# GpSimd forms every second product of a selective scan, and rows of B and C are spread over the partitions by transfers

## The edit

GpSimd, not VectorE, forms the product of du with B in the odd steps, between the sum of the step before and its own work on the even step. B and C of a batch are copied once to SBUF (bc_rows) and stored to a scratch tensor in DRAM; from there transfers issued by ScalarE spread one row over 128 partitions, for B in odd steps (b_sb, one buffer) and for C in all steps (c_sb, two buffers). PE spreads only B of the even steps, and ScalarE's copies of C are gone. The PSUM bank that holds the projection is freed by ScalarE's copy of the rows.

```diff
@@ -176,6 +176,7 @@
 
     x2_dram = nc.dram_tensor("x2_scratch", (B, S, D), fp32, kind="Internal").ap()
     x_t = x.rearrange("b (t p) d -> b p t d", p=P)
+    rows_dram = nc.dram_tensor("rows_scratch", (2 * NS, S), fp32, kind="Internal").ap()
     x2_t = x2_dram.rearrange("b (t p) d -> b p t d", p=P)
     out_t = out.rearrange("b (t p) d -> b p t d", p=P)
     ctx_t = ctxT.rearrange("b (c p) l -> b p c l", p=P)
@@ -274,7 +275,8 @@
             tanh_c, u = dA[0], dA[1]
             expx, onep, logp = ring0, ring1, dA[0]
             c_sb = sb("c_sb", [P, 2, S])
-            dtlow = sb("dtlow", [RANK, S])
+            b_sb = sb("b_sb", [P, S])
+            dtlow, bc_rows = b_sb[0:RANK, :], b_sb[2 * RANK:2 * RANK + 2 * NS, :]
             bc_parts = sb("bc_parts", [3 * 2 * NS, S], bf16)
             bc_rest = c_sb[0:3 * 2 * NS, 0, :]
             bc_mid = c_sb[0:3 * 2 * NS, 1, 0:S // 2].bitcast(bf16)
...
@@ -357,11 +359,14 @@
             inv_copied = signal("inv_copied", TWOS, credit=True)
             av_done = signal("av_done", UNITS)
             out_ready = signal("out_ready", TWOS, credit=True)
-            b_spread = signal("b_spread", NS)
-            c_spread = signal("c_spread", NS)
-            c_copied = signal("c_copied", NS, credit=True)
+            b_spread = signal("b_spread", NS // 2)
+            rows_ready = signal("rows_ready", 1, credit=True)
+            rows_stored = signal("rows_stored", 16)
+            c_loaded = [signal(f"c_loaded{k}", 16 * NS // 2) for k in range(2)]
             decay_ready = signal("decay_ready", 2 * NS)
-            fed = signal("fed", NS)
+            fed = signal("fed", NS // 2)
+            b_loaded = signal("b_loaded", 16 * NS // 2)
+            pool_fed = signal("pool_fed", NS // 2)
             scanned = signal("scanned", NS)
             weighed = signal("weighed", NS)
             summed = signal("summed", 16 * NS)
...
@@ -395,7 +401,7 @@
                     sc_uses.append(q_uses(g + 1)[k // 2])
             sc_uses += [("inp", 0, (inp_evac, 1, 1)), ("inp", 1, (inp_evac, 2, 1)),
                         ("in", 0, (in_evac, 1, 1)), ("in", 1, (in_evac, 2, 1)), ("wo", 0, (x1_ready, 1, 0)),
-                        ("xp", 0, (bc_read, 1, 1)), ("wo", 1, (x1_ready, 2, 0)), ("dt", 0, (dt_evac, 1, 1)),
+                        ("xp", 0, (rows_ready, 1, 1)), ("wo", 1, (x1_ready, 2, 0)), ("dt", 0, (dt_evac, 1, 1)),
                         ("wo", 2, (x1_ready, 3, 0)), ("dt", 1, (dt_evac, 2, 1))]
             assert len(sc_uses) % 2 == 0
             sc_place = {(kind, n): at for at, (kind, n, _) in enumerate(sc_uses)}
...
@@ -755,18 +762,16 @@
                             score(i, n)
                         if 4 <= n <= UNITS + 2 and n % 2 == 0:
                             spread_inverse(i, n // 2 - 2)
-                        if s >= 0 and not scanning:
+                        if s >= 0 and not scanning and s % 2 == 0:
                             if s == 0:
                                 pe.wait_ge(*bc_ready(i, 1))
-                            pe.wait_ge(*(c_copied(i, s) if s else c_copied.before(i, NS)))
+                            else:
+                                pe.wait_ge(*fed(i, s // 2))
                             spread(s).then_inc(b_spread.sem, 1)
                         if 2 <= n <= UNITS + 1:
                             transpose_probs(i, n - 2, (0,))
                         if 3 <= n <= UNITS + 2:
                             values(i, n - 3)
-                        if scanning:
-                            pe.wait_ge(*fed(i, s + 1))
-                            spread(NS + s).then_inc(c_spread.sem, 1)
                         if 2 <= n <= UNITS + 1:
                             transpose_probs(i, n - 2, (1,))
                         if n in (0, 1) and not first:
...
@@ -859,11 +864,26 @@
                         act.wait_ge(*out_ready(i, p))
                     copy(rT[:, :, :].rearrange("p a q -> p (a q)"), tr_bank("inv", p)[:, 0:2 * P]).then_inc(inv_copied.sem, 1)
 
-                def c_copy(i, s):
-                    act.wait_ge(*c_spread(i, s + 1))
+                def store_rows(b):
+                    act.wait_ge(*rows_ready(b, 1))
+                    act.sem_inc(row_issued, 1)
+                    act.dma_start(rows_dram, bc_rows).then_inc(rows_stored.sem, 16)
+
+                def load_b(i, s):
+                    if s == 1:
+                        act.wait_ge(*rows_stored(i, 16))
+                    else:
+                        act.wait_ge(*pool_fed(i, s // 2))
+                    act.sem_inc(row_issued, 1)
+                    act.dma_start(b_sb[:, :], rows_dram[s].partition_broadcast(P)).then_inc(b_loaded.sem, 16)
+
+                def load_c(i, s):
+                    if s == 0:
+                        act.wait_ge(*bc_ready(i, 1))
                     if s >= 2:
                         act.wait_ge(*weighed(i, s - 1))
-                    copy(c_sb[:, s % 2, :], BC[:, :]).then_inc(c_copied.sem, 1)
+                    act.sem_inc(row_issued, 1)
+                    act.dma_start(c_sb[:, s % 2, :], rows_dram[NS + s].partition_broadcast(P)).then_inc(c_loaded[s % 2].sem, 16)
 
                 def normalise(o, src):
                     for t in range(NT):
@@ -920,7 +940,10 @@
                         last.then_inc(comp_ready.sem, 1)
                     if n == UNITS + 9:
                         act.wait_ge(*xp_done(b, 1))
-                        copy(dtlow[:, :], sc_slot("xp", 0)[6 * NS:6 * NS + RANK, 0, :]).then_inc(dtlow_ready.sem, 1)
+                        copy(dtlow, sc_slot("xp", 0)[6 * NS:6 * NS + RANK, 0, :]).then_inc(dtlow_ready.sem, 1)
+                        act.wait_ge(*bc_read(b, 1))
+                        copy(bc_rows, sc_slot("xp", 0)[0:2 * NS, 0, :]).then_inc(rows_ready.sem, 1)
+                        store_rows(b)
                     if n in (UNITS + 10, UNITS + 12):
                         k = (n - UNITS - 10) // 2
                         act.wait_ge(*dt_done(b, k + 1))
@@ -963,8 +986,10 @@
                     for n in range(FIRST, LAST + 1):
                         s, scanning = STEP_AT.get(n, (-1, 0))
                         front(i, n, first)
-                        if n - 1 in STEP_AT and STEP_AT[n - 1][1]:
-                            c_copy(i, STEP_AT[n - 1][0])
+                        if s >= 0 and not scanning:
+                            if s % 2 == 0:
+                                load_b(i, s + 1)
+                            load_c(i, s)
                         if s >= 0:
                             j = 2 * s + scanning
                             for h in (j,) if j < 2 else (2, 3) if j == 2 else (j + 1,):
@@ -1081,7 +1106,7 @@
 
                 def feed(i, s):
 
-                    dve.wait_ge(*b_spread(i, s + 1))
+                    dve.wait_ge(*b_spread(i, s // 2 + 1))
                     if s == 0:
                         dve.wait_ge(*sp_step(i, 5))
                     if s >= 3:
@@ -1092,7 +1117,10 @@
                 def scan(i, s):
 
                     dve.wait_ge(*decay_ready(i, 2 * s + 2))
-                    dve.wait_ge(*fed(i, s + 1))
+                    if s % 2 == 0:
+                        dve.wait_ge(*fed(i, s // 2 + 1))
+                    else:
+                        dve.wait_ge(*pool_fed(i, s // 2 + 1))
                     r = ring[s % 3]
                     V.tensor_tensor_scan(r, dA[s % 2][:, :, :].rearrange("p m l -> p (m l)"), r, 0.0, ALU.mult, ALU.add)\
                         .then_inc(scanned.sem, 1)
...
@@ -1257,7 +1285,7 @@
                             invert(i, n // 2 - 1)
                         if s >= 0 and scanning:
                             scan(i, s)
-                        elif s >= 0:
+                        elif s >= 0 and s % 2 == 0:
                             feed(i, s)
                         if n == FIRST + 2 and not first:
                             gate(i)
@@ -1309,11 +1337,21 @@
                     pool.wait_ge(*done(i, 1))
                     G.tensor_tensor(shift[:, 0:width], mean[:, 0:width], rstd[:, 0:width], ALU.mult).then_inc(done.sem, 1)
 
+                def feed(i, s):
+                    if s == 1:
+                        pool.wait_ge(*sp_step(i, 5))
+                    else:
+                        pool.wait_ge(*summed(i, 16 * (s - 2)))
+                    pool.wait_ge(*b_loaded(i, 16 * (s // 2 + 1)))
+                    G.tensor_tensor(by_rows(ring[s % 3]), du[:, :, :], b_sb[:, :].unsqueeze(1).broadcast_to([P, NI, S]), ALU.mult)\
+                        .then_inc(pool_fed.sem, 1)
+
                 def turn(i, last_turn):
                     for s in range(NS):
-
+                        if s % 2 == 0:
+                            feed(i, s + 1)
                         pool.wait_ge(*scanned(i, s + 1))
-                        pool.wait_ge(*c_copied(i, s + 1))
+                        pool.wait_ge(*c_loaded[s % 2](i, 16 * (s // 2 + 1)))
```

(12 more changed lines are left out.)

## What the kernel has to compute

```python
# B_=4, L=512, d_inner=512, d_state=16
x_dbl = jnp.einsum('bdl,ed->bel', x, x_proj_w)
dt_low, Bm, Cm = jnp.split(x_dbl, [dt_rank, dt_rank + d_state], axis=1)
dt = jax.nn.softplus(einsum('brl,dr->bdl', dt_low, dt_proj_w) + dt_proj_b[None, :, None])
A = -jnp.exp(A_log)
def step(state, inp):              # over the 512 tokens
    d, b, c, u = inp
    dA = jnp.exp(d[..., None] * A)
    state = state * dA + (d * u)[..., None] * b[:, None, :]
    y = jnp.einsum('bdn,bn->bd', state, c)
    return (state, y)
```

## Baseline

| what | value |
|---|---|
| median of 3 runs | 1334.79 us (1329.8 to 1340.65) |
| profiled execution, its own time | 1329.63 us |
| its span, from first to last instruction | 1327.8 us |
| PE busy in the span | 1045.8 us (79%) |
| VectorE (DVE) busy | 1006.4 us (76%) |
| ScalarE (ACT) busy | 746.5 us (56%) |
| GpSimd (POOL) busy | 472.7 us (36%) |
| mean granted clock of PE, as a share | 0.914 |

### Profiler output for the unedited kernel

One profiled execution on the slowest core, in us unless ns is written; L12 is line 12 of the kernel. 1 busy time (PEld: TensorE's weight loads), 2 busy tenths in 40 slices (PEclk: granted clock), 3 DMA queues, 4 the chain that ended last, 5 costly groups with the idle time before them and its releaser, 6 DMA issues. The chain is left out here.

```text
span 1327.8 us, 16178 instructions
## 1 busy us (share of the span) xinstructions
PE 1045.8 (79%) x5469; PEld 574.1 (43%) x5490; DVE 1006.4 (76%) x1006; ACT 746.5 (56%) x1495; POOL 472.7 (36%) x187
## 2 busy tenths in 40 slices
PE   6469887986889799588878967888942278999997
PEld 3135454533445454344555424555421133444443
DVE  2599898567989866798996679889898699544344
ACT  3478686437768754677776267778302143444442
POOL 0035454302555530165454004555565235101010
PEclk9679998997899899889989997999985589999999
DMA  9025554400855460075545206555700510202020
GB/s 305 1 47 109 106 120 94 113 0 16 191 104 103 96 143 2 8 167 105 114 88 127 76 8 147 116 111 104 195 20 32 192 41 0 96 1 95 0 95 32
DMA packets 35241, 116.86 MB, mean 88 GB/s; under 512 B 6352, under 2 KB 7120, under 8 KB 25952
## 3 DMA queue, kind: packets, MB, share of 16 engines
q0 software_dynamic: 9216, 67.11, 25.4%
q1 hardware_dynamic: 25952, 48.80, 10.9%
HBM read 36.21 MB, written 8.39 MB: 34 GB/s over the span
## 5 line engine op out<-in xcount | busy, mean ns | idle before, releaser
L1317 POOL TENSOR_TENSOR ring<-ring,c_sb 128x2048 f32<-128x2048 f32 x44 | 199.5, 4534 | 288.8 <-DVE ring L1097 262.3
L564 PE MATMUL SC<-k_sb,queries 128*128 128x512 f32 (+3 forms) x512 | 189.5, 481 | 25.5 <-ACT queries L806 15.9
L1097 DVE TENSOR_TENSOR_SCAN ring<-dA,ring 128x2048 f32<-128x2048 f32 x44 | 197.1, 4480 | 2.5 <-ACT dA L842 2.5
L842 ACT ACTIVATE dA<-dt,A 128x511 f32<-128x511 f32 x256 | 170.5, 722 | 5.4 <-DVE dA L1178 5.3
L830 ACT ACTIVATE probs<-SC,nmax 128x128 f32<-128x128 f32 (+3 forms) x256 | 132.6, 527 | 42.9 <-DVE nmax L1065 42.7
L604 PE MATMUL AV<-probsT,v_sb 128*64 128x128 f32 x1280 | 103.1, 292 | 60.9 <-DVE heads_out L1079 60.2
L806 ACT ACTIVATE probsT<-TR 128x512 f32<-128x512 f32 (+1 forms) x192 | 100.9, 528 | 70.1 <-PE TR L579 68.6
L1065 DVE TENSOR_REDUCE nmax<-SC 128x2 f32<-128x256 f32 (+3 forms) x128 | 104.3, 815 | 38.2 <-PE SC L566 38.0
L1521 DVE SCALAR_TENSOR_TENSOR hlo<-hid,hscale,hhi 128x512 f16<-128x512 f32 x64 | 68.6, 1080 | 83.8 <-ACT hhi L1580 83.7
L564 PEld LDWEIGHTS SC<-k_sb,queries 128*128 128x128 f32 x512 | 88.6, 208 | 76.1 <-issue 45.4
L579 PE MATMUL TR<-ident,probs 128*128 128x128 f32 x640 | 110.6, 289 | 10.8 <-DVE xs L1049 6.7
(11 more groups left out here) (195 smaller groups left out, 1915.9 us busy)
## 6 DMA issues: line engine op xcount, KB each, us to landing
y<-ring POOLq DMA_DIRECT2D x44, 1024.0 KB, 7.0
y<-padded POOLq DMA_DIRECT2D x20, 1024.0 KB, 7.3
xn<-in_x SPq DMA_DIRECT2D x5, 1024.0 KB, 5.1
zn<-x_scratch SPq DMA_DIRECT2D x5, 1024.0 KB, 7.7
xs<-in_x SPq DMA_DIRECT2D x4, 1024.0 KB, 10.9
queries<-rot SPq DMA_DIRECT2D x64, 64.0 KB, 2.0
x_scratch<-xs SPq DMA_DIRECT2D x4, 1024.0 KB, 5.0
chunk<-in_w_blocks SPq DMA_DIRECT2D x4, 1024.0 KB, 10.0
```

Of the source, the lines that this page charges most:

```text
L564: mm(o[:, e, 0:keys], q_sb[:, g % 2, 2 * a + e, qt * P:(qt + 1) * P], k_sb[:, g, 0:keys], start=True, stop=False)
L842: last = nc.scalar.activation(dA[s % 2][:, m, 1:S], dt[:, m, 1:S], ACT.Exp, scale=A[:, m, s:s + 1])
L1097: V.tensor_tensor_scan(r, dA[s % 2][:, :, :].rearrange("p m l -> p (m l)"), r, 0.0, ALU.mult, ALU.add)\
L1317: G.tensor_tensor(by_rows(ring[s % 3]), by_rows(ring[s % 3]), c_sb[:, s % 2, :].unsqueeze(1).broadcast_to([P, NI, S]), ALU.mult).then_inc( ...
```

## On the chip

The edit cost 8.5% of the run time.

The changed kernel takes 1444.97 us (median of 4 runs, 1442.23 to 1448.25), the kernel before 1333.62 us in the same comparison: a ratio of 1.0851, 95% interval 1.082 to 1.0882, or 111 us slower. The prediction was 1280 us.

A forecast was written before the change was run, and what follows sets the result against it. VectorE, busy 109.86 us of a 120 us stretch, was taken to set the scan's pace; of the 73 us leaving it three quarters, 55 us, were subtracted from 1334.8 us, giving 1280 us, range 1256 to 1314.

The forecast's parts named there:

- does GpSimd hold the scan up?: Scan, two steps: GpSimd's three products and two issues need 15.4 us against 20.6 now, some 18.5 after; it fits.
- VectorE sets the pace, and most of 73 us comes back: Scan beside attention: VectorE, busy 109.86 of 120 us, is the limit; 32 products of 2.27 us leave it.
- three quarters of 73 us: Share of VectorE's removed product time counted as gain, 55 us; PE, 83% busy, takes over part of the bound.
- The relief of PE and ScalarE: PE loses 96 of 128 spreads (37 us) and waits for C's copies; ScalarE loses 64 copies (38 us).
- The odd products came in time: GpSimd's odd product can run after the previous step's sum is issued, while VectorE forms and scans the even one.
- the transfers of rows: ScalarE issues 100 transfers; a 256 KB row spread by transfer has half a step or more before it is needed.
- The path to a slower kernel that was named: GpSimd's product, its waits or added traffic make 32 odd scans 4.5 us late: 71 us lost, 1406 us; slower 0.10.

## Looking back

### Why the prediction was wrong

- The main cause of the 111 us, and the step that failed: "does GpSimd hold the scan up?" The prediction costed GpSimd's products against GpSimd's own time alone, and found that they fit. It put the time that they take from VectorE at nothing, without a reason. What they took was time in which VectorE can't scan. A scan with both operands in SBUF that begins while GpSimd runs a product of two SBUF operands stands until GpSimd has ended: 41 of 64 scans lasted what was left of GpSimd's instruction plus 4.3 us, the median scan in ring0 and ring1 went from 4.4 to 6.2 us, and the scans together from 292.5 to 395.9 us. The gating product, with two SBUF operands as well, took another 12 us. Two further kernels, with each scan cut in four, its multiplication made a minimum, one row of B spread a batch and every product still on GpSimd, differ in one operand alone: with the scan's first operand read from PSUM the kernel took 1339.9 us, with that operand in SBUF 1477.1 us (the kernel before took 1331.8 us beside them).
- The Trainium skill has this rule: "SBUF — State Buffer", section "SBUF: two separate sides", says that VectorE and GpSimd share a pair of ports, that a VectorE instruction with two SBUF inputs and a GpSimd instruction that reads SBUF take it as an exclusive lock for the whole instruction, and that the other one blocks. By that rule the trace agrees: a scan that began with 4.23 us of a GpSimd product left took 8.53 us.
- The failed step in numbers. For two steps the prediction summed 15.4 us of GpSimd (three products and two issues of transfers) against 20.6 us. The sum that mattered is that of all instructions that exclude each other: two scans of 4.40 us, two weightings (GpSimd's multiplication by C) and one odd product of 4.53 us make 22.4 us for two steps, more than the 20.6 us that they had. Before it was 17.9 us, and what was left of weightings at the start of scans came to 13 us in the whole run; now 24 of the 41 held scans are held by weightings, for 56 us. The sum isn't a sharp limit: with only half of the product formed it is 20.2 us, less than 20.6, and that kernel still took 55 us more than the one before.
- The step "VectorE sets the pace, and most of 73 us comes back" failed as well, on its own. With GpSimd's product cut to a sixteenth (the rest left out), scans were at 4.4 us in the median and VectorE was busy 132.3 us of a 159.9 us stretch in place of 148.0, and the kernel took 1330.5 us against 1331.3 us before. A busy share of 92% had been read as a bound. But in the step looked at the product stood where VectorE would else have waited for the scores from PE: taking 2.28 us away lengthened that wait from 1.55 to 3.75 us, and the next scan began no earlier. Over the whole run VectorE's wait for the scores grew from 38.0 to 68.7 us. The term of the sum, three quarters of 73 us, was worth nothing in a run in which scans took only 5 us more than before. That run had the transfers too, and a PE clock of 0.90 in the stretch against 0.92; that neither hid a part of the gain isn't shown.
- The scans' added time counts in full while the products' does not. With a sixteenth, half and the whole of the product the scans took 5, 57 and 103 us more than before, and the kernel -1, +55 and +111 us. The likely reason, argued from the order and the waits and not tested by itself: a scan stands in VectorE's order ahead of the row maximum and of the multiplication that frees the PSUM bank of the attention's values, and PE and ScalarE wait for both. PE's wait for that multiplication (heads_out) was 60 us before, 78 with a sixteenth of the product and 136 with the whole; ScalarE's for the maxima was 43, 44 and 102 us.
- The relief of PE and ScalarE, which the prediction counted in its favour, brought nothing together with the transfers that pay for it: with these kept and all products back on VectorE the kernel took 1334.8 us against 1331.3, a ratio of 1.0012 with an interval of 0.9991 to 1.0033. Relief and transfers weren't measured apart.
- Two steps held. The odd products came in time (2.3 us of idle time before scans in all), and the transfers of rows held nothing up that the time shows: they landed in 3.6 to 4.4 us, GpSimd waited for them only before the first product of a batch (61 us in four waits), and the kernel that had all their transfers without the GpSimd products was no slower. The path to a slower kernel that was named, at 1406 us and with one chance in ten for any slower kernel, had odd scans wait for a product that comes late. That isn't what happened: those waits are the 2.3 us, and even and odd scans alike were held while they ran.
- What stays open: how much of the 111 us came by way of the lower granted clock of PE (0.92 to 0.84 in the stretch of a batch, in which PE also waited more). PE was busy 1074.7 us against 1045.8 although it lost 96 spreads of 0.39 us. In the pair of kernels that differ in one operand the clock over the whole span was 0.89 to 0.90 with the operand in PSUM and 0.86 to 0.87 with it in SBUF, so it came with the exclusion there too; no run changed it by itself. Nor was it tried whether the weighting of the even steps fits again if the odd product is placed elsewhere.

### What to carry to other kernels

Before moving work between VectorE and GpSimd, add up the instructions of both that have two operands in SBUF, as if they ran on one engine: here 17.9 us of 20.6 us before and 22.4 us after. A sum above the period can't fit; one below it can still cost, as 20.2 us of 20.6 cost 55 us here, because the engines' orders make the instructions meet. An operand in PSUM takes a VectorE instruction out of that sum: scans and products with one operand in PSUM weren't held here. And ask of the instruction that leaves what its engine waits for next; if that is another engine, its time may not be won: here 2.28 us became 2.20 us of waiting.

### What the runs showed of the hardware

- An instruction that is held by the other engine is recorded as busy, not as waiting: the scan's record grew from 4.4 to up to 9.4 us, while the idle time of VectorE that GpSimd's product ended was 2.3 us before all scans together. The sign is a duration with an unchanged minimum and a moved median.
- Cutting a scan in four doesn't soften the exclusion: with parts of 1.2 us and both operands in SBUF the kernel took 1477 us, more than the 1445 us of whole scans, though its PE had fewer rows to spread.
- A GpSimd product of a sixteenth of the columns isn't a sixteenth of 4.5 us at its shortest: it took from 0.45 us, and 2.0 us at the median in ring0 and ring1, with scans beside it.
- One operand in PSUM is enough: beside a running GpSimd product or weighting, 23 VectorE products of du and BC took 2.25 to 2.29 us, and 128 scan parts 1.19 to 1.22 us, as without it.
